# Row maxima of a two-stage attention kernel handed over by chunks of 512 queries, with a shorter lead and a reordered start

**Profiler page.** How to read it: one execution, slowest core, us unless ns; L and a number is a source line. 1 busy time by engine, 2 the same in 40 slices (tenths; PEclk the granted TensorE clock), 3 DMA queues, 4 the chain that set the end, 5 groups by cost and what they waited for, 6 DMA issues and landing times.

```text
span 1578.6 us, 28016 instructions
## 1 busy us (share of the span) xinstructions
PE 1393.6 (88%) x10140; PEld 523.9 (33%) x10140; DVE 1216.7 (77%) x2972; ACT 1007.6 (64%) x1444; POOL 374.5 (24%) x791
## 2 busy tenths in 40 slices
PE   2578988998999999989999979999999999999495
PEld 1123333333322222322333433433333332344363
DVE  2578888788899999877977858999899998722232
ACT  2127776765778887765787545677877776775131
POOL 5241004402410000321330420133321041021514
PEclk9569999998999999998999988999999998999598
DMA  3633222131131111130131211021201110000000
GB/s 92 166 102 111 44 47 46 40 95 42 26 105 26 26 27 42 32 99 18 23 101 31 48 24 26 7 47 24 92 18 32 38 26 11 6 3 18 15 1 14
DMA packets 61081, 70.68 MB, mean 45 GB/s; under 512 B 18768, under 2 KB 33040, under 8 KB 60944
## 3 DMA queue, kind: packets, MB, share of 16 engines
q1 hardware_dynamic: 60944, 68.90, 17.5%
HBM read 35.97 MB, written 32.77 MB: 44 GB/s over the span
## 4 chain that ended last, share of the span: by engine, by line
PE 64%; DVE 16%; POOL 7%; ACT 5%; issue 4%; DMA 2%; SPq 2%; POOLq 0%; ACTq 0%; DVEq 0%
PE PS L533 20%; PE PS L493 12%; DVE mx L686 10%; PE PS L509 9%; PE PS L618 8%; PE PS L629 8%; ACT PR L868 3%; PE PS L552 2%; DVE bnst L697 2%; PE PS L471 2%; DMA L<-o_st 1%; SPq L1123 1%; DVE masked L683 1%; POOL rstd L983 1%; PE PS L516 1%
## 5 line engine op out<-in xcount | busy, mean ns | idle before, releaser
L686 DVE TENSOR_REDUCE mx<-PS 128x1 f32<-128x512 f32 x1280 | 804.7, 682 | 85.1 <-PE PS L493 82.2
L868 ACT ACTIVATE PR<-PS 128x1024 f32<-128x1024 f32 (+3 forms) x645 | 589.4, 927 | 257.6 <-PE PS L509 158.4
L533 PE MATMUL PS<-PR,vsb 128*32 128x512 f32 (+3 forms) x3584 | 447.4, 572 | 0.0
L493 PE MATMUL PS<-K,Q 48*128 48x512 bf16 (+3 forms) x1792 | 405.1, 376 | 47.9 <-DMA K<-k_st 23.2
L509 PE MATMUL PS<-Q,K 51*128 51x512 bf16 (+3 forms) x1792 | 319.0, 367 | 39.4 <-ACT PR L868 13.9
L493 PEld LDWEIGHTS PS<-K,Q 48*128 48x128 bf16 x1792 | 118.3, 94 | 462.9 <-DVE mx L686 155.7
L683 DVE CUSTOM_DVE_ANT_0 masked<-PS,causal 128x384 bf16<-128x384 f32 (+3 forms) x512 | 224.9, 486 | 59.9 <-PE PS L493 58.2
L870 ACT ACTIVATE PR<-PS 128x512 f32<-128x512 f32 (+3 forms) x251 | 141.6, 564 | 89.2 <-PE PS L509 71.2
L964 POOL CAST mparts<-nm 128x32 bf16<-128x32 f32 x32 | 6.8, 211 | 653.9 <-DVE nm L690 653.8
L813 DVE SCALAR_TENSOR_TENSOR acc<-PS,wt,acc 128x128 f32<-128x128 f32 x256 | 77.8, 345 | 108.1 <-PE PS L629 104.4
L509 PEld LDWEIGHTS PS<-Q,K 51*128 51x128 bf16 x1792 | 89.9, 95 | 213.0 <-DVE mx L686 62.0
(11 more groups left out here) (112 smaller groups left out, 949.6 us busy)
## 6 DMA issues: line engine op xcount, KB each, us to landing
q_st<-part SPq DMA_DIRECT2D x48, 256.0 KB, 3.4
k_st<-part SPq DMA_DIRECT2D x48, 256.0 KB, 4.0
Q<-q_st SPq DMA_DIRECT2D x64, 192.0 KB, 3.6
K<-k_st SPq DMA_DIRECT2D x64, 192.0 KB, 4.6
o_st<-OS SPq DMA_DIRECT2D x256, 18.0 KB
oT<-o_st SPq DMA_DIRECT2D x8, 512.0 KB, 4.6
X<-in_L_attn_x_dram SPq DMA_DIRECT2D x4, 512.0 KB, 5.2
out_dram<-acc SPq DMA_DIRECT2D x8, 256.0 KB, 2.3
```

Source lines behind the costliest of these rows:

```text
L493: nc.tensor.matmul(bank[:, 0:width], q[rows, g, qt * P:(qt + 1) * P], k[rows, g, half * CH:half * CH + width], start=True, stop=True).then ...
L533: ins = nc.tensor.matmul(PS[32 * h:32 * h + 32, AC, o:CH], vsb[j % VRING][:, kt, 9 * head:9 * head + 32], PR[t % PRING][:, h, o:CH], start ...
L686: V.tensor_reduce(top, bank[:, 0:width], AX.X, ALU.max, negate=True).then_inc(vector_taken, 1)
L868: A.activation(to[:, 2 * g:2 * g + 2, o:CH], PS[:, lo:hi + 1, o:CH], ACT.Exp).then_inc(scalar_taken, 1)
```

**Timings so far.**

- median of three runs: 1577.48 us
- the profiled execution's own time: 1580.87 us
- its span in the profile: 1578.6 us
- TensorE (PE) busy: 1393.6 us, 88%
- VectorE (DVE) busy: 1216.7 us, 77%
- ScalarE (ACT) busy: 1007.6 us, 64%
- GpSimd (POOL) busy: 374.5 us, 24%

**Reference program.**

```python
# layer 0: 16 heads of 8 columns, 4 key heads shared, causal
logits = einsum('bghnd,bmhd->bghnm', q / sqrt(8), k)
attn   = softmax(where(causal, logits, -1e10))
out    = layernorm(einsum('bghnm,bmhd->bghnd', attn, v)) * g + b
x      = x + layernorm(out @ Wo + bo)
# layer 1: 16 heads of 8 columns, no mask, then 8 experts, top 2
scores = einsum('bhqd,bhkd->bhqk', q, k) * 8 ** -0.5
y      = ln(src + softmax(scores) @ v @ Wo + bo)
h      = relu(einsum('nd,edf->enf', y, W1) + b1)
ff     = einsum('ne,end->nd', top2_weights, einsum('enf,efd->end', h, W2) + b2)
x      = x + layernorm(ln(y + ff))
```

**Modification.**

`LEAD` goes from 22 to 14. A unit is now two parts (`SUBS`), one for each chunk of 512 queries, and its rows are ordered by chunk. Maxima are merged, split, transposed, stored and loaded once for each part: 64 times instead of 32, each with half of the data. A part whose rows meet one half of the keys only writes its maxima with no merge. The units of layer 1, batch row 0 come after one unit of layer 0, batch row 2 instead of three. Norm pieces are moved out of the two steps before a part's last rows. VectorE takes the first statistics before it sets the four `K` buffers to ones, and no longer presets `mx`. For the first projection ScalarE issues the stores of the keys' parts and SyncE those of the queries' parts; for all later ones SyncE issues both. The buffers `OS` alternate by part as before.

```diff
-LEAD = 22
+LEAD = 14
+MX = NT // NC * 4 * MROWS
-         ((0, 0, range(4)), (0, 1, range(4)), (0, 2, range(3)), (1, 0, range(4)), (0, 2, range(3, 4)),
+         ((0, 0, range(4)), (0, 1, range(4)), (0, 2, range(1)), (1, 0, range(4)), (0, 2, range(1, 4)),
+SUBS = [(u, c) for u in range(len(ORDER)) for c in range(NC)]
+def key_tiles(a, c):
+    return range(4 * (c + 1) if a == 0 else NT)
-def rows_of(a):
+def rows_of(a, c):
-    for qt in range(NT):
+    for qt in range(4 * c, 4 * c + 4):
-ROWS_END = [BASE[u] + len(STEPS[ORDER[u][0]]) - 1 - LEAD for u in range(len(ORDER))]
+ROWS_END = [BASE[w] + steps_in(w) - 1 - LEAD for w in range(len(SUBS))]
+    def norm(self, piece, t):
+        while any(end in (t + 1, t + 2) for end in ROWS_END):
+            t += 1
+        return self.put(piece, t, False)
     def prep(self, j, t, apart=True):
-        self.put(("prep", j, "ln"), t, False)
+        t = self.norm(("prep", j, "ln"), t)
...
             def scores(t, g):
-                if s == 0 and g == 0:
-                    pe.wait_ge(max_loaded[u % QRING], 32 * (u // QRING + 1))
+                if kt == 0 and g == 0:
+                    pe.wait_ge(max_loaded[w % (QRING * NC)], 32 * (w // (QRING * NC) + 1))
...
             for t in range(FIRST, END):
-                for u in range(len(ORDER)):
-                    if ROWS_END[u] + 2 == t:
-                        maxima(u)
+                for w in range(len(SUBS)):
+                    if ROWS_END[w] + 2 == t:
+                        maxima(w)
...
+            def row_max(w, r):
+                if r == 0 or (not one_half(w) and r == len(rows) - 1):
+                    wait(dve, max_split, w - 1)
+                if one_half(w):
+                    top = nm[w % 2][:, qt - 4 * c, 2 * hp + g:2 * hp + g + 1]
+                else:
+                    top = mx[w % 2][:, qt - 4 * c, 2 * hp + g, half:half + 1]
...
             dve.wait_ge(const_ready, 2)
-            for k in range(2):
-                for a in range(2):
-                    V.memset(mx[a][k][:, :, :, :], 3e38)
-            for buf in KB:
-                ins = V.memset(buf[:, :, :], 1.0)
-            ins.then_inc(cleared, 1)
             for t in range(FIRST, END):
+                if t == FIRST + 1:
+                    for buf in KB:
+                        ins = V.memset(buf[:, :, :], 1.0)
+                    ins.then_inc(cleared, 1)
...
                         A.copy(parts[i][1][:, :], qk[i][:, :]).then_inc(second_ready, 1)
+                    if j == 0:
+                        act.wait_ge(parts_ready, 2)
+                        store_parts(act, j, 1)
...
-            def load_max(u):
+            def load_max(w):
+                u, c = SUBS[w]
                 k = u % QRING
-                sp.wait_ge(max_stored, 16 * (u + 1))
+                sp.wait_ge(max_stored, 16 * (w + 1))
                 for hp in range(2):
                     rows = slice(64 * hp + ROWS, 64 * hp + ROWS + MROWS)
-                    sp.dma_start(QB[k][rows, :, :].rearrange("m g (t q) -> m g t q", q=P),
-                                 m_st[u][:, hp].rearrange("t m g q -> m g t q")).then_inc(max_loaded[k], 16)
+                    sp.dma_start(QB[k][rows, :, c * CH:(c + 1) * CH], m_st[w][hp].rearrange("m g t q -> m g (t q)")
+                                 ).then_inc(max_loaded[w % (QRING * NC)], 16)
...
                     if piece[2] == "store":
-                        store_parts(piece[1])
+                        j = piece[1]
+                        for i in range(1 if j == 0 else 2):
+                            sp.wait_ge(parts_ready, 2 * j + i + 1)
+                            store_parts(sp, j, i)
```

More of the change, by code:

```diff
@@ L44 @@
 OUTS = [(0, 0), (0, 1), (1, 0), (0, 2), (1, 1), (0, 3), (1, 2), (1, 3)]
-def steps_of(a):
-    return [(c, kt) for c in range(NC) for kt in range(NT) if a == 1 or kt * P < (c + 1) * CH]
-def rows_of(a):
+SUBS = [(u, c) for u in range(len(ORDER)) for c in range(NC)]
+SUB_NO = {sub: w for w, sub in enumerate(SUBS)}
+def key_tiles(a, c):
+    return range(4 * (c + 1) if a == 0 else NT)
+def rows_of(a, c):
     out = []
-    for qt in range(NT):
+    for qt in range(4 * c, 4 * c + 4):
         for half in range(NC):
@@ L59, in rows_of, with steps_in, one_half, unit_base @@
     return out
-STEPS = [steps_of(a) for a in range(2)]
-ROWSOF = [rows_of(a) for a in range(2)]
+KEYS = [[key_tiles(a, c) for c in range(NC)] for a in range(2)]
+ROWSOF = [[rows_of(a, c) for c in range(NC)] for a in range(2)]
 BASE = []
 AT = []
-for u_, (a_, _, _) in enumerate(ORDER):
+for w_, (u_, c_) in enumerate(SUBS):
     BASE.append(len(AT))
-    AT += [(u_, s_) for s_ in range(len(STEPS[a_]))]
+    AT += [(w_, s_) for s_ in KEYS[ORDER[u_][0]][c_]]
 LAST = len(AT)
-ROWS_END = [BASE[u] + len(STEPS[ORDER[u][0]]) - 1 - LEAD for u in range(len(ORDER))]
 UNIT_NO = {unit: u for u, unit in enumerate(ORDER)}
-def batch_end(a, b):
[L75 to L85, removed]
+def steps_in(w):
+    u, c = SUBS[w]
+    return len(KEYS[ORDER[u][0]][c])
+def one_half(w):
+    u, c = SUBS[w]
+    return ORDER[u][0] == 0 and c == 0
+ROWS_END = [BASE[w] + steps_in(w) - 1 - LEAD for w in range(len(SUBS))]
+def unit_base(u):
+    return BASE[SUB_NO[(u, 0)]]
+def unit_end(u):
+    w = SUB_NO[(u, NC - 1)]
+    return BASE[w] + steps_in(w)
+def batch_end(a, b):
+    return unit_end(UNIT_NO[(a, b, UPB - 1)])
 class Schedule:
@@ L149, in out @@
         t = self.outputs("out", b, t)
-        self.put(("out", b, "ln1"), t, False)
+        t = self.norm(("out", b, "ln1"), t)
         t = self.put(("out", b, "yt"), t + 4)
@@ L153, in out @@
         t = self.put(("out", b, "w", 1), t + 1)
-        return self.put(("out", b, "ln2"), t, False)
+        return self.norm(("out", b, "ln2"), t)
     def front(self, b, t):
@@ L160, in front @@
         t = self.put(("moe", b, "w", 1), t + 1)
-        self.put(("moe", b, "ln4"), t, False)
+        t = self.norm(("moe", b, "ln4"), t)
         t = self.put(("moe", b, "ft"), t + 6)
@@ L247, in work, with first_query, rows_at @@
         self.clock[engine] += cost
+def first_query(w, kt):
+    u, c = SUBS[w]
+    return max(0, kt * P - c * CH) if ORDER[u][0] == 0 else 0
 def width_of(t):
[L252 to L255, removed]
+    return CH - first_query(*AT[t])
+def rows_at(w):
+    u, c = SUBS[w]
+    return ROWSOF[ORDER[u][0]][c]
 banks = Banks()
 for t_ in range(FIRST, END):
-    for u_ in range(len(ORDER)):
-        if ROWS_END[u_] + 2 == t_:
-            banks.product(("max", u_), "vector", 1, MAKING["max"], READING["max"])
+    for w_ in range(len(SUBS)):
+        if ROWS_END[w_] + 2 == t_:
+            banks.product(("max", w_), "vector", 1, MAKING["max"], READING["max"])
     if -LEAD <= t_ < LAST - LEAD:
-        u_, s_ = AT[t_ + LEAD]
+        w_, s_ = AT[t_ + LEAD]
         for r_ in range(0, 2):
-            width_ = ROWSOF[ORDER[u_][0]][4 * s_ + r_][2] / CH
-            banks.product(("row", u_, 4 * s_ + r_), "vector", 1, 0.11 * width_, 0.1 + 0.53 * width_)
+            width_ = rows_at(w_)[4 * s_ + r_][2] / CH
+            banks.product(("row", w_, 4 * s_ + r_), "vector", 1, 0.11 * width_, 0.1 + 0.53 * width_)
     if -1 <= t_ < LAST - 1:
@@ L307, in sandwich @@
         o_st = [dram(f"o_st{a}", (UNITS, HG, HD + 1, N), FP32) for a in range(2)]
-        m_st = dram("m_st", (len(ORDER), NT, 2, MROWS, 2, P), BF16)
+        m_st = dram("m_st", (len(SUBS), 2, MROWS, 2, NT // NC, P), BF16)
         wq_s = [sb(f"wq{a}", [P, D]) for a in range(2)]
@@ L342, in sandwich @@
         OS = [sb(f"OS{c}", [P, CH]) for c in range(NC)]
[L343 to L346, removed]
+        mx = [sb(f"mx{k}", [P, NT // NC, 4, 2]) for k in range(2)]
+        nm, nm2 = [sb(f"nm{k}", [P, NT // NC, 4]) for k in range(2)], sb("nm2", [P, NT // NC, 4])
+        mparts = [sb(f"mparts{k}", [P, 2, MROWS, 2, NT // NC], BF16) for k in range(2)]
+        mrow = sb("mrow", [MX, P], BF16)
         oT, L, rl = sb("oT", [P, N]), sb("L", [H * NT, P]), sb("rl", [P, NT, H])
@@ L371, in sandwich @@
         max_split, max_stored = sem("max_split"), sem("max_stored")
-        max_loaded = [sem(f"max_loaded{k}") for k in range(QRING)]
+        max_loaded = [sem(f"max_loaded{k}") for k in range(QRING * NC)]
         qk_loaded = [sem(f"qk_loaded{k}") for k in range(QRING)]
@@ L443, in of_tiles, with part_end, os_stored, store_parts @@
             return slice(n * NT // NC * D, (n + 1) * NT // NC * D)
[L445 to L456, removed]
+        def part_end(t):
+            w, s = AT[t]
+            return s == steps_in(w) - 1
+        ENDED = [AT[t][0] + part_end(t) for t in range(LAST)]
+        def os_stored(w, k):
+            return 64 * ((w + 2 - k) // 2)
+        def store_parts(eng, j, i):
+            a, b = PREPS[j]
+            st, which = ((q_st[a], QPARTS), (k_st[a], KPARTS))[i]
+            view = st.rearrange("(b u) j c d n -> b c (u j) d n", u=UPB)[b]
+            for c in range(NB):
```

(173 more changed lines are left out.)

**Predicted.** TensorE was taken to set the pace between the first 100 us and last 130 us. The sum was 1577.5 - 20 + 6 + 1 = 1564.5 us, predicted as 1565 us, range 1550 to 1583.

**Effect.** The kernel now needs 3.5% more time.

The changed kernel takes 1635.51 us (median of 4 runs, 1630.65 to 1639.59) against 1579.49 us of the kernel before in the same comparison: a ratio of 1.0353, 95% interval 1.0313 to 1.0394. It is 3.5% slower. The forecast was 1565 us.

What follows compares the result with a forecast made beforehand.

Steps and rivals of the forecast that it cites:

- a loss of 1 us on balance: Handover of the maxima, 64 times not 32: moved norms take some waiting away, twice the occasions and three-step gap add; +1 us.
- The forecast's strongest rival: Each of 32 added handovers meets the same wait for GpSimd or queue: 25.7 us more, about 1589 us; slower by >0.5%: 0.11.
- First scores earlier: At the start, before the first transposed scores at 102.69 us: first scores come about 20 us earlier.
- Rows and projections moved into the middle: Rows of eight steps and two value projections move into stretches that TensorE fills; about 6 us given back.
- Behind the last values: At the end: experts pushed out of the last steps fall partly into idle time behind the last values; no change.
- TensorE set the pace of the middle: Between the first 100 us and last 130 us TensorE sets the pace, so gains come mainly before the first scores.
- 4 + 3 forecast: At the start: 4 us from clearing K behind the first statistics, 3 us from sharing SyncE's issues with a second queue.
- against 13: Lead before the first scores: eight fewer steps alone, 8 x 2.3 = 18 us, counted as 13 for norm and projections.

**Why the prediction was wrong.**

**The main cause.** The change put layer norms of GpSimd into the very steps in which the rows of a part end. GpSimd ran such a norm, 7 to 12 us, before the split of the maxima of about 1 us. TensorE, whose transpose of the maxima stands at the head of the step two later, stood still with all that came behind it: 71.0 us in sum behind the first scores, against 12.7 us before the change. With the split taken ahead of the side pieces of its step, and nothing else changed, the kernel took 1559.86 us instead of 1635.51, and that idle time fell to 5.3 us. The same edit in the kernel before gave a ratio of 1.0001, so it is no gain of its own. The Trainium skill (PSUM — Partial Sum Buffer, Engine vs sequencer instructions) says that GpSimd's queue is strictly first in, first out, and that TensorE's products start in program order. The trace agrees: a split that had its last input at 602.91 us began at 613.65 us, when the norm's last operation ended, and no product ran in the 11.25 us before the transpose.

**The step that failed.** The prediction counted a loss of 1 us on balance for handing the maxima over 64 times instead of 32, on the ground that "moved norms take some of that away". It took the helper that moves the norms at its purpose. Read against the loop of GpSimd, where the side pieces of a step run ahead of its split, the helper's condition excludes the two steps before the rows end and not the step in which they end, so it moves norms from a place where they had one or two steps more to finish to the worst one. With the helper switched off the kernel took 1584.52 us, 51 us less, and the idle time was 32.4 us. The forecast's strongest rival, in which each of the 32 added handovers meets the old wait, named the right engine, but added the old sum of 25.7 us once more and came to 1589 us. The number of handovers was not what mattered: with all 64 in place and the split ahead, the idle time was 5.3 us. The 25.7 us were also a row of weight loads; the products themselves had stood still for 12.7 us. That row of before had the sign: its longest wait, 8.6 us, was one norm placed one step ahead of the split, and 14 of its 17 waits were under 1 us. The start held such a wait too. A norm stood in the step in which the first part's rows end, and TensorE idled 9.86 us before the first transpose; with the split ahead this was 3.98 us, and the first scores came at 77.8 instead of 80.0 us.

**The sum, term by term**, by the two profiles (1578.6 to 1637.8 us, 59.2 us more):

| Term | Forecast | Measured |
|---|---|---|
| First scores earlier | -20 | -22.7 |
| TensorE idle before the transposes | +1, with the other costs of handing over | +58.3 |
| Rows and projections moved into the middle | +6 | +8.3, with the other costs of handing over |
| The rest of the middle | 0 | +13.0 |
| Behind the last values | 0 | +2.3 |

The third term comes from the run with the split ahead: its middle, from first scores to last values, took 1352.7 us against 1351.8 before, with 7.4 us less idle time before the transposes. It is the net of two larger ones. The middle took 1365.7 us with the split ahead and `LEAD` = 22, so the shorter lead took 13.0 us out of it, and the rest of the change put 13.9 us in. The four middles, first scores to last values: before, after, then with the split ahead and `LEAD` = 14, and the same with `LEAD` = 22 (start:end, length, busy us and instructions of PE, PEld, DVE, ACT and POOL, then PEclk, DMA share and GB/s):

```profile
102.70:1454.50 1351.80, 1268.70 (x9576) 447.25 (x9576) 1124.16 (x2673) 964.61 (x1384) 280.71 (x591) 0.97 0.17 41
80.00:1511.40 1431.40, 1293.24 (x9626) 455.99 (x9625) 1153.90 (x2774) 965.22 (x1387) 316.11 (x735) 0.93 0.16 41
77.80:1430.50 1352.70, 1265.79 (x9626) 448.81 (x9625) 1150.56 (x2774) 965.90 (x1387) 319.19 (x736) 0.97 0.18 44
97.10:1462.80 1365.70, 1270.37 (x9614) 450.91 (x9615) 1132.16 (x2721) 965.68 (x1378) 307.72 (x720) 0.97 0.17 43
```

The fourth term is what remains of the 79.6 us that the middle lost, and it went away with the split moved ahead: that edit alone took the middle from 1431.4 to 1352.7 us, 78.7 us, of which only 65.7 are idle time before the transposes. TensorE's clock is behind it. For the same 9626 products TensorE was busy 27.5 us longer with the waits in place (1293.2 against 1265.8), at a granted clock of 0.93 against 0.97, while its other idle time was 14.5 us shorter. Over the whole run the mean granted clock is 0.937 before, 0.916 after and 0.950 with the split ahead. The stretches of the changed kernel from its longest wait on show the clock:

```profile
603.00:614.80 11.80, 0.55 (x9) 0.03 (x1) 2.48 (x4) 0.00 (x0) 10.98 (x18) 0.67 0.00 0
614.80:620.00 5.20, 5.20 (x37) 1.70 (x37) 3.33 (x13) 3.60 (x5) 0.00 (x0) 0.50 0.13 29
...
644.00:650.00 6.00, 2.01 (x24) 1.01 (x18) 5.83 (x10) 1.92 (x5) 0.00 (x0) 0.82 0.06 12
650.00:656.00 6.00, 6.00 (x38) 1.46 (x36) 3.92 (x7) 1.04 (x3) 0.00 (x0) 0.50 0.00 0
656.00:661.00 5.00, 5.00 (x25) 1.14 (x21) 3.82 (x7) 2.50 (x3) 0.00 (x0) 0.50 0.00 0
661.00:666.00 5.00, 5.00 (x24) 1.53 (x26) 3.98 (x7) 3.97 (x8) 0.00 (x0) 0.50 0.09 18
666.00:672.00 6.00, 6.00 (x32) 2.25 (x24) 5.00 (x17) 2.29 (x5) 1.86 (x10) 0.52 0.00 0
672.00:680.00 8.00, 8.00 (x76) 3.37 (x69) 6.78 (x13) 4.32 (x8) 5.59 (x12) 1.00 0.38 88
```

**What was right.** TensorE set the pace of the middle: it was busy for 1268.7 of its 1351.8 us before. The start gained 6.0 us to the landing of `K` (52.85 to 46.83), against 4 + 3 forecast. From there to the first scores it was 16.7 us less (49.9 to 33.2), against 13. The experts pushed out of the last steps by the shorter lead cost little: behind the last values it was 126.7 us with 14 and 126.2 with 22, both with the split ahead. With the norm's wait out of the way the kernel is at 1559.86 us, 18 us faster than before, near the 13 us that the forecast had for the whole. That this total comes out near is partly luck, as two errors behind it have opposite signs.

**Two sizes behind a near total.** The gain of the shorter lead was counted at the start alone, 13 us, with 6 us given back in the middle: 7 us in all. With the split ahead, `LEAD` = 22 took 1591.69 us and `LEAD` = 14 took 1559.86: 32 us for eight steps. The first scores came 19.3 us earlier (97.1 to 77.8). The rows reached their last handover within 3.6 us of each other, and behind it the values ended 28.7 us sooner: eight steps of 3.6 us each at the end, where no rows are made, a gain that the forecast put at nothing. Between the first scores and the last handover the eight steps cost 15.7 us, not 6. The order of the units did not matter much: put back alone, it gave 1640.55 us against 1635.51. The other size is the rest of the change. With the split ahead and `LEAD` = 22 the kernel is some 14 us slower than the kernel before (1591.69 against 1577.61), although its first scores start 5.6 us earlier. Its middle took 13.9 us more for nearly the same busy time of TensorE (1270.4 against 1268.7 us), so this is idle time, and not before the transposes (8.9 us against 12.7). The cause stays open: the handover by chunks, the order of rows and units, and the moved norms were not tried apart at that lead.

**What to carry to other kernels.**

When a rule moves work away from a deadline, write down the order of the engine's queue in the step where the work now lands: an engine that runs in order makes a 1 us task wait for the whole 12 us piece ahead of it, and the engine behind waits as well. Read the longest wait of a row and what stood ahead of it before multiplying the total by a count. Where an engine is ahead by a number of steps, price a step of that lead in three places: shortening it takes steps from the start and from the end, and turns as many in the middle into full ones. Here eight steps gave 19.3 us and 28.7 us, and cost 15.7 us.

**What the runs showed of the hardware that had not been expected.**

TensorE stayed at half clock while it was fully busy. From 650 to 672 us of the changed kernel's span its rows show 22.0 us of work in 22.0 us at a granted clock of 0.50 to 0.52, the level of 1.2 GHz. Just before, at 648.59 us, a wait of 3.99 us had ended. In the 8 us after the stretch the clock was 1.00. Eight products with values on 512 columns took 1.94 us there and 1.00 to 1.07 us at full clock. The Trainium skill (TensorE: Matmul & The Clock Gate, What's actually happening) says that activity releases the throttle; these 22 us were active throughout and it was not released in them, so here the measurement decides.

GpSimd's power operation on 128x8 values took 1.65 us, nearly half of what the eight operations that then normalise 128x1024 values took together (3.45 us).
